# One list of 71 expert tiles instead of two of 63 and 15, with deep weight loads, late result reads and scaling on ScalarE

**Trace summary.** How to read it: one execution, slowest core, us unless ns; L and a number is a source line. 1 busy time by engine, 2 the same in 40 slices (tenths; PEclk the granted TensorE clock), 3 DMA queues, 4 the chain that set the end, 5 groups by cost and what they waited for, 6 DMA issues and landing times.

```text
span 386.4 us, 8021 instructions
## 1 busy us (share of the span) xinstructions
PE 277.4 (72%) x2148; PEld 247.2 (64%) x2148; DVE 276.5 (72%) x513; ACT 219.4 (57%) x659; POOL 190.0 (49%) x186
## 2 busy tenths in 40 slices
PE   4124834756758988988988996998899988888200
PEld 2004724635638986976977985997888877778100
DVE  3779999999999989989988998913000000289996
ACT  3341441444468699589689679566666665656100
POOL 6074006508408737856855874875774444424300
PEclk9999965966959999999999999999999999989755
DMA  7999996111156165246426416616676656795141
GB/s 261 412 412 413 413 406 256 35 34 37 40 138 165 39 160 141 68 108 164 110 85 167 122 58 165 159 50 171 177 204 161 162 139 158 223 316 196 57 166 54
DMA packets 33812, 65.70 MB, mean 170 GB/s; under 512 B 5751, under 2 KB 16333, under 8 KB 33387
## 3 DMA queue, kind: packets, MB, share of 16 engines
q1 hardware_dynamic: 29083, 56.47, 46.9%
q0 software_dynamic: 4544, 8.47, 6.4%
q10 hardware_dynamic: 144, 0.26, 0.2%
HBM read 36.64 MB, written 29.45 MB: 171 GB/s over the span
## 4 chain that ended last, share of the span: by engine, by line
DVE 34%; PE 30%; ACT 13%; issue 10%; SPq 6%; DMA 5%; POOL 2%; ACTq 0%; POOLq 0%
PE pH L804 11%; DVE av L570 8%; PE pY L818 7%; DVE prod L534 5%; ACT h L432 4%; DVE SF L536 4%; PE pO L751 4%; PE pZ L751 4%; SPq L209 3%; DVE prod L680 2%; DMA xg<-xs 2%; DVE prod L683 1%; SPq L250 1%; DVE prob L561 1%; ACT prob L400 1%
## 5 line engine op out<-in xcount | busy, mean ns | idle before, releaser
L337 POOL DMA_INDIRECT yd<-yb,xg x78 | 92.9, 1191 | 86.2 <-ACT yb L440 61.3
L331 POOL DMA_INDIRECT xs<-zrow,row_x x64 | 79.3, 1238 | 70.8 <-DMA xs<-fill 26.5
L432 ACT ACTIVATE h<-pH,w1b 128x128 f32<-128x128 f32 x312 | 89.6, 376 | 39.9 <-PE pH L804 37.5
L804 PE MATMUL pH<-xgT,w1b 128*128 128x128 f32 x624 | 88.5, 286 | 12.2 <-issue 4.4
L804 PEld LDWEIGHTS pH<-xgT,w1b 128*128 128x128 f32 x624 | 78.2, 197 | 21.5 <-issue 17.4
L818 PE MATMUL pY<-w2T,h 128*128 x624 | 84.8, 280 | 7.2 <-ACT yb L440 4.3
L818 PEld LDWEIGHTS pY<-w2T,h 128*128 128x128 f32 x624 | 77.4, 195 | 9.5 <-issue 9.5
L570 DVE TENSOR_TENSOR av<-prob,kk 128x2048 f32<-128x2048 f32 x32 | 72.1, 2314 | 0.3
L653 DVE TENSOR_TENSOR av<-av 128x512 f32<-128x512 f32 x8 | 5.4, 678 | 69.5 <-DMA av<-yd 69.5
L751 PE MATMUL pO<-ident,av 128*128 128x128 f32 x256 | 35.3, 298 | 9.4 <-DVE av L570 9.4
L534 DVE TENSOR_TENSOR prod<-pX,kk 128x4608 f32<-128x4608 f32 x8 | 39.6, 4949 | 2.8 <-ACT kk L386 2.8
(11 more groups left out here) (125 smaller groups left out, 322.2 us busy)
## 6 DMA issues: line engine op xcount, KB each, us to landing
w1b<-in_w1s_dram SPq DMA_DIRECT2D x78, 258.0 KB, 2.8
xs<-fill SPq DMA_DIRECT2D x22, 780.0 KB, 21.2
xg<-xs SPq DMA_DIRECT2D x78, 65.0 KB, 2.3
av<-yd SPq DMA_DIRECT2D x8, 512.0 KB, 4.8
w2T<-in_w2t_dram SPq DMA_DIRECT2D x1, 2048.0 KB, 12.2
xall<-in_x_dram SPq DMA_DIRECT2D x1, 2048.0 KB, 17.3
out_dram<-prod SPq DMA_DIRECT2D x8, 256.0 KB, 2.0
xTall<-in_xt_dram SPq DMA_DIRECT2D x1, 1792.0 KB, 7.7
```

The costliest lines, as they stand in the source:

```text
L331: GP.indirect_dma_start(xs[g], index, zrow[:, c * J + j, t, :], None).then_inc(scattered[c], 16)
L337: GP.indirect_dma_start(yd, index, yb[:, n % NY, :], None, bounds_check=C * 128 * J * TOP - 1, oob_is_err=False).then_inc(y_out[n % NY], 16)
L432: last = A.activation(h[:, n % 2, q], pH[n % 2][:, 128 * q:128 * q + 128], ACT.Gelu, bias=w1b[:, n % NB, FF + q:FF + q + 1])
L804: last = PE.matmul(pH[u][:, 128 * q:128 * q + 128], w1b[:, w, 128 * q:128 * q + 128], xgT[:, u], start=True, stop=True)
```

**Timings so far.**

| what | value |
|---|---|
| median of 3 runs | 387.41 us (387.14 to 388.51) |
| profiled execution | 388.14 us, span 386.4 us |
| busy shares | PE 72%, VectorE 72%, ScalarE 57%, GpSimd 49% |
| VectorE busy in 200 to 250, 250 to 300, 300 to 340 us | 45.29, 4.94, 2.97 us |
| TensorE busy in 250 to 300, 300 to 340, 340 to 360 us | 46.15, 33.80, 17.73 us |
| chain: first slot listed by chunk 6 enters TensorE at | 265.56 us |
| last transposed slot, last `yb` eviction start at | 353.7, 360.2 us |
| chain: address loads (L250) of two slots on SyncE's queue | 259.16 and 261.46 us |
| slots evicted in 340 to 350 us | 3, at a DMA share of 0.97 |
| `yd` to `av` load, 512 KB, median from issue to landing | 4.8 us |
| last VectorE operation on the chain starts, lasts | 383.22, 0.69 us |

**Computes.**

```python
def modulated_linear(x, s, aff_w, aff_b, w, b):      # per batch row
    style = s @ aff_w.T + aff_b
    w_mod = w[None] * style[:, None, :]
    demod = rsqrt(sum(w_mod * w_mod, axis=2) + EPS)
    return einsum('bni,boi->bno', x, w_mod * demod[:, :, None]) + b

def cond(x, s, ...):                  # x (32, 128, 128), s (32, 64)
    kx = modulated_linear(x, s, k_...).reshape(B, N, 16, 8)
    scores = einsum('bnhd,bnjd->bnhj', kx, kx) / sqrt(8)   # heads of one token
    out = einsum('bnhj,bnjd->bnhd', softmax(scores), kx)
    return modulated_linear(out, s, o_...)

def ffn(x, Wr, br, W1, b1, W2, b2, ln_w, ln_b):      # 4096 tokens, E=8, H=128, F=512
    topk_vals, topk_idx = top_k(x @ Wr.T + br, 2)
    topk_w = softmax(topk_vals)
    for e in range(8):
        cw = sum(topk_w * (topk_idx == e), axis=-1)
        out += cw[:, None] * (gelu(x @ W1[e].T + b1[e]) @ W2[e].T + b2[e])
    return layernorm(out + x) * ln_w + ln_b

result = x + ffn(cond(x, cond_512))
```

**Patch.** There is one group: 71 slots, released as tiles fill; the list of chunk 7 is made in two parts, slots 49 to 56 first (tiles that hold rows of earlier chunks come first), 57 to 70 after. Row buffers are 24 instead of 10; the weight buffers are 7, with 15 more in attention's buffers for slots 49 to 63. All result reads are issued after the last slot load; those of chunks 0 to 6 wait for slots 0 to 62 to land, that of chunk 7 for all 71. ScalarE does the scale and bias of the normalisation, VectorE the rest, and the eight `finish` steps run after all eight `total` steps. The fills of `xs` go ahead of the loads of `w2T` and `x`, `xt` is loaded by chunk on ScalarE's queue, and adding `ln_b` to the residual moves from GpSimd to VectorE.

```diff
-    GROUPS = (7, 1)
-    KS = [TOP * J * n + E - 1 for n in GROUPS]
+    K = TOP * J * C + E - 1
+    LISTS = C + 1
+    CAP = C * J
-    NX, NB, NY = 10, 5, 4
+    NX, NB, NY = 24, 7, 4
...
+    def known(r):
+        return K if r == LISTS - 1 else TOP * J * (r + 1) - E + 1
+    release = [min(r for r in range(LISTS) if n < known(r)) for n in range(K)]
+    def chunk_of(r):
+        return min(r, C - 1)
...
+        q = max(q, (chunk_of(release[n]) + 2) * PLACES + START)
...
-        xTall = sb("xTall", [F, B, N])
+        x_in = sb("x_in", [F, 2, J, N])
+        pair = sb("pair", [128, 4 * J * H * H])
...
+        late = [pair[:, n:n + W1B] for n in range(0, 4 * J * H * H - W1B + 1, W1B)]
+        flat = prod[:, :, :, :].rearrange("p j r f -> p (j r f)")
+        late += [flat[:, n:n + W1B] for n in range(0, J * R * F - W1B + 1, W1B)]
+        LATE = next(n for n in range(K) if chunk_of(release[n]) == C - 1)
+        def up_weights(n):
+            if LATE <= n < LATE + len(late):
+                return late[n - LATE], None
+            m = n if n < LATE else n - len(late)
+            return w1b[:, m % NB], m - NB
...
-                load(xTall[:, J:C * J], xt[:, J:C * J], xT_in[1])
-                load(w2T[:, :, :, :], w2t, s["w2_in"])
-                load(xall[:, :, :], x, s["x_in"])
+                load(x_in[:, 1], xt[:, J:2 * J], xT_in[1])
                 sp.wait_ge(s["fill_set"], 1)
...
+                for n in range(0, TILES * W, FILL * W):
+                    m = min(FILL * W, TILES * W - n)
+                    load(whole[:, n:n + m], rows[:, 0:m], s["filled"])
+                load(w2T[:, :, :, :], w2t, s["w2_in"])
+                load(xall[:, :, :], x, s["res_in"])
...
+                def load_slot(n):
+                    p, r = home(n)
+                    sp.wait_ge(s["slots_ready"], r + 1)
+                    sp.wait_ge(scattered[chunk_of(r)], 16 * TOP * J)
+                    if n >= NX:
+                        sp.wait_ge(y_out[(n - NX) % NY], 16 * ((n - NX) // NY + 1))
...
+                    weights, used = up_weights(n)
+                    if used is None:
+                        sp.wait_ge(s["s_ready"], C)
+                        sp.wait_ge(s["av_ready"], C * J)
+                    elif used >= 0:
+                        sp.wait_ge(s["h_ready"], used + 1)
+                    load(weights, w1s[bass.ds(expert * F, F), :], w1_in[n % NX])
...
                 def results_in(c):
-                    if a == 0:
-                        group_landed(sp, g)
+                    last = K if c == C - 1 else TOP * J * (C - 1) + E - 1
+                    for u in range(NY):
+                        sp.wait_ge(y_out[u], 16 * len(range(u, last, NY)))
...
-                for n in range(K):
-                    load_slot(n)
-                    early = n - (SLOT0[-1] + NB + 2)
-                    if 0 <= early < FIRST[-1]:
-                        results_in(early)
+                for n in range(K):
+                    load_slot(n)
+                for c in range(C):
+                    results_in(c)
...
+                def scale_results(c):
+                    act.wait_ge(s["dev_ready"], 1 + c // (C // 2))
+                    for j in range(J):
+                        b = c * J + j
+                        last = A.activation(res[:, c, j], yg[:, c, j, 0], ACT.Identity, scale=y1[:, b], bias=nb[:, b])
+                    last.then_inc(s["scaled"], 1)
...
                 def finish(c):
-                    for j in range(J):
-                        b = c * J + j
-                        last = V.tensor_scalar(out=res[:, c, j], in0=yg[:, c, j, 0], scalar1=y1[:, b], scalar2=nb[:, b],
-                                               op0=ALU.mult, op1=ALU.add)
-                    link(last)
+                    dve.wait_ge(s["scaled"], c + 1)
...
+                def combine():
+                    for c0 in range(0, C, C // 2):
+                        for c in range(c0, c0 + C // 2):
+                            last = total(c)
+                        link(last)
+                        inverse_deviations(c0, c0 + C // 2)
+                    for c in range(C):
+                        finish(c)
...
+                complete_last()
                 list_slots(C - 1)
-                for g in range(G):
-                    combine(FIRST[g], FIRST[g] + GROUPS[g])
+                list_slots(C)
+                for c in range(C):
+                    shift_residual(c)
+                combine()
```

More of the change, by code:

```diff
@@ L41, in adaln_ffn @@
     TOP = 2
-    GROUPS = (7, 1)
-    G = len(GROUPS)
-    FIRST = [sum(GROUPS[:g]) for g in range(G)]
-    CAP = [n * J for n in GROUPS]
-    KS = [TOP * J * n + E - 1 for n in GROUPS]
-    SLOT0 = [sum(KS[:g]) for g in range(G)]
-    K = sum(KS)
+    K = TOP * J * C + E - 1
+    LISTS = C + 1
+    CAP = C * J
     OFFSET = E * (E - 1) // 2
     W = F + 2
-    NX, NB, NY = 10, 5, 4
+    NX, NB, NY = 24, 7, 4
     PLACES, START = 8, 4
@@ L57, in adaln_ffn @@
     NOWHERE = 1.0
[L59 to L69, removed]
+    def known(r):
+        return K if r == LISTS - 1 else TOP * J * (r + 1) - E + 1
+    release = [min(r for r in range(LISTS) if n < known(r)) for n in range(K)]
     def home(n):
-        c = release[n]
-        g, a = group_of(c)
-        return n - SLOT0[g] - TOP * J * a + E - 1, c
+        r = release[n]
+        return n - TOP * J * r + E - 1, r
+    def chunk_of(r):
+        return min(r, C - 1)
     slot_at, q = {}, 0
     for n in range(K):
-        q = max(q, (release[n] + 2) * PLACES + START)
+        q = max(q, (chunk_of(release[n]) + 2) * PLACES + START)
         slot_at[q] = n
@@ L82, in adaln_ffn @@
     LAST = q
-    xs = [nc.dram_tensor(f"xs{g}", ((E * CAP[g] + E - 1) * 128, W), f32, kind="Internal").ap() for g in range(G)]
+    TILES = E * CAP + E - 1
+    xs = nc.dram_tensor("xs", (TILES * 128, W), f32, kind="Internal").ap()
     yd = nc.dram_tensor("yd", (C * 128 * J * TOP, F), f32, kind="Internal").ap()
@@ L122, in adaln_ffn @@
         xT, kT, oT, zT = (sb(n, [F, J, N]) for n in ("xT", "kT", "oT", "zT"))
-        kk = sb("kk", [128, 2, J, 2, F])
+        pair = sb("pair", [128, 4 * J * H * H])
+        kk = pair[:, 0:4 * J * F].rearrange("p (u j a f) -> p u j a f", u=2, j=J, a=2)
+        prob = pair[:, 4 * J * F:8 * J * F].rearrange("p (u j h s) -> p u j h s", u=2, j=J, h=H)
         prod = sb("prod", [128, J, R, F])
         SF = sb("SF", [128, J, 2, H, H])
-        prob = sb("prob", [128, 2, J, H, H])
         mx, rs, rinv = sb("mx", [128, J, H]), sb("rs", [128, J, H]), sb("rinv", [128, J, H])
@@ L136, in adaln_ffn @@
         row_x = sb("row_x", [128, C, TOP, J], i32)
-        region = sb("region", [128, G, E])
-        base = sb("base", [128, 2, E])
+        region = sb("region", [128, E])
+        base = sb("base", [128, C, E])
         ended = sb("ended", [128, E], i32)
-        full = sb("full", [128, C + G, E], i32)
-        first = sb("first", [128, C + G, E])
+        tiled = sb("tiled", [128, E], i32)
+        full = sb("full", [128, LISTS + 1, E], i32)
+        first = sb("first", [128, LISTS + 1, E])
         earlier = sb("earlier", [128, E, 2, E])
@@ L147, in adaln_ffn @@
         found = sb("found", [128, 2])
-        slotno = sb("slotno", [128, C, 2])
-        slot_tab = sb("slot_tab", [128, C, 2], i32)
+        slotno = sb("slotno", [128, LISTS, 2])
+        slot_tab = sb("slot_tab", [128, LISTS, 2], i32)
         W1B = FF + Q
@@ L165, in adaln_ffn @@
         yg = av[:, :, :, :].rearrange("p j h f -> p (j h f)").rearrange("p (c j t f) -> p c j t f", c=C, j=J, t=TOP)
-        res = prod[:, :, :, :].rearrange("p j r f -> p (j r f)")[:, 0:C * J * F].rearrange(
-            "p (c j f) -> p c j f", c=C, j=J)
+        res = yg[:, :, :, 1]
         pX, pO, pZ, pR, pG, pY = (pb(n) for n in ("pX", "pO", "pZ", "pR", "pG", "pY"))
@@ L178, in tiles @@
             return p[:, :].rearrange("p (j n) -> p j n", j=J)
-        names = ["heads_in", "small_in", "norm_in", "b2_in", "b2_kept", "b2_placed", "w2_in", "fill_set", "one_set",
+        names = ["heads_in", "small_in", "norm_in", "b2_in", "b2_kept", "b2_placed", "w2_in", "filled", "fill_set", "one_set",
                  "const0", "const1", "squared", "b2_split", "style_ps", "style_ready", "dsum_ps", "std_ready",
@@ L185, in adaln_ffn @@
                  "slots_ready", "xg_ps", "xgT_ready", "h_ps", "h_ready", "y_ps", "y_ready",
-                 "x_in", "x_shifted", "fin_ready", "out_done", "dve_chain"]
+                 "res_in", "x_shifted", "dev_ready", "scaled", "fin_ready", "out_done", "dve_chain"]
         s = {n: sem(n) for n in names}
         xT_in = [sem(f"xT_in{n}") for n in range(2)]
-        filled = [sem(f"filled{g}") for g in range(G)]
         scattered = [sem(f"scattered{c}") for c in range(C)]
         xg_in = [sem(f"xg_in{n}") for n in range(NX)]
-        w1b_in = [sem(f"w1b_in{n}") for n in range(NB)]
+        w1_in = [sem(f"w1_in{n}") for n in range(NX)]
```

(102 more changed lines are left out.)

6 lines of the change are left out of this document (3 added, 3 removed).

**Predicted.** It took attention on VectorE, then the slots, then VectorE's normalising as bounds; seven slots (17 us) gained, some 3 us given back, a span of 372.5 us, 373.5 us as timed, with 367 to 381 us holding it 8 times in 10.

**Effect.** The edit saved 1.3% of the run time.

| | before | after |
|---|---|---|
| median | 387.89 us (4 runs) | 382.68 us (4 runs, 381.71 to 383.99) |
| ratio | | 0.9869, 95% interval 0.9831 to 0.9906 |
| span of the profiled execution | 386.4 us | 380.0 us |

A forecast was written before the change was run, and what follows sets the result against it.

The forecast's parts named there:

- the forecast's sum: End of kernel: slot 62 landed at 327, first read at 332, finishes done at 370, store 2.5 us, span 372.5 us.
- The first read: Start of the tail: slot 62 landed at 327 us, the first read of results there at 332 us.
- The queue: SyncE's slot loads: 2.3 us to issue a slot, said to be just under the slots' pace.
- Slot 62 itself: Late slots: its result evicted at about 323 us and landed at 327 us.
- The seven slots: Slots after chunk 6's scatter: 29 steps instead of 36, last result evicted at 342.5 instead of 360.2, 17 us gained.
- The attention stretch: Up to about 250 us: VectorE nearly always busy with attention, nothing taken from it, expected to stay.
- The tail from the first total to the end: VectorE's end from 332 us: totals of 2.65 us, eight finishes of 1.43 us to 370, store 2.5; no shorter.
- The last result: End of the slots: last slot enters TensorE at about 336 us, its result evicted at about 342.5 instead of 360.2.
- The strongest way to the slower side: Slots: bunched loads and reads slow them to 3.06 us, 29 steps take 89 us, time about 391 us; slower by over 0.5%: 0.04.

**Why the prediction was right in direction and wrong in size.**

**The main cause.** The kernel ends with one stretch of VectorE, the totals and the finishes, which starts when the first read of the slots' results has landed. That read left later than before (336.1 against 331.25 us), so the gain is the shorter stretch: 37.1 us instead of 48.2. Some 9 us of it (eight finishes of 1.33 instead of 2.48 us) came because ScalarE took the scaling. With the scaling put back on VectorE alone the changed kernel took 390.55 us, 1.0064 times the kernel before (1.0031 to 1.0096): without that part the change loses. The gain is smaller than forecast because the first read was issued 9 us later than the forecast's sum had it.

**The first read.** This is the step of the sum that failed. It was put at about 327 us, the moment at which slot 62 was to have landed; it was issued at 336.1. Two things make up the 9 us. The landing of slot 62, which parts them, is an estimate: its scatter started at 326.80, and 3.76 us, the landing time of that scatter in a run that left out the weight loads of the last 14 slots, puts it at 330.6.

- *The queue, some 5.5 us.* The prediction had SyncE's 2.3 us a slot, and used it only to say that the slots keep their pace. It put nothing for the queue: 22 loads, started at 284.3 when the last chunk's scatter had landed, end at 335.6 (22 times 2.33), and all reads stand behind them. SyncE never waited for slot 62. With the seven reads issued from ScalarE's queue instead, under the same constant of 63, the first left at 330.76 and the kernel took 377.43 us against 382.68. With those 14 weight loads left out, SyncE got to the reads at 330 and the kernel took 374.95 us. The kernel before already showed this term: its first read also stood behind the loads of slot 70 and left at 331.25, 9.15 us after slot 62's scatter had started at 322.10.
- *Slot 62 itself, some 3.6 us.* Its result was evicted at 325.6, not 323, and from there to landing it took some 4.9 us where 4 had been put in. It came late because slot 49 had to wait for the last chunk's scatter, which landed at 284.25. The forecast had the load a little before TensorE would reach the slot at 285, so that little is lost. The load did start then, but the rows were there only at 287.0. TensorE, which takes that slot's rows ahead of slot 48's matmuls, had stood 3.4 us for them, and its granted clock was 0.50 from 288 to 290 us. With the eight scatters of the last chunk issued in one piece, these waits went from 4.0 to 0.6 us, slot 62 was scattered at 322.57 (322.10 in the kernel before), the row of loads and the first read came 4.3 us earlier, and the kernel took 377.87 us.

**The seven slots.** The prediction called them 17 us gained. The last slot did come 16.6 us earlier (344.76 against 361.35), but by the prediction's own sum, which runs through slot 62 and VectorE, they gain nothing: its 13.9 us of span are 3.7 us of earlier first total and 10.2 us of shorter stretch. In both kernels the reads of chunks 0 to 6 wait for the same 63 slots, and the seven removed ones stand behind them. In the kernel before the last slot was off the path: chunk 7's rows were read from 363.50 on, and VectorE took them at 376.20. What the seven slots gave is room for the shorter stretch. The changed kernel wants chunk 7's rows at 361.44. In a run that issued the seven reads ahead of the last three slot loads, VectorE waited for chunk 7, and 5.72 us passed from the last scatter to its total; with a last scatter at 361.35 this puts it at 367.1, an estimate of 5.6 us given back. No run kept 78 slots with the new tail, so this part is not shown.

**The constants 63 and 71.** The reads of chunks 0 to 6 wait for 63 landed slots, that of chunk 7 for all 71. With 71 for every read the first read left at 346.97, and the kernel took 391.5 us. So the 63 is worth about 9 us; only it cannot act at its full worth, because SyncE comes to it about 5 us after it is met.

**What held, and what was luck.** The attention stretch stayed (the scatter of chunk 6 landed at 259.9 instead of 259.1). The tail from the first total to the end was forecast at 40.5 us and took 39.8: totals of 2.65 us, finishes of 1.33 where 1.43 was said, 2.7 for the store. From the first total on the sum was right; the total was put at 332 and came at 340.16. The last result was forecast to be evicted at 342.5 and was at 343.6, but by two errors that nearly cancel: the 3.4 us of waiting were not in it, and the slots from 49 to 70 were then 2.28 us apart instead of 2.45.

**The strongest way to the slower side** was that the slots slow to 3.06 us each. (Three in 10 us, from which this was taken, would be 3.3, and by the prediction's own terms 3.06 adds up to about 390, not 391.) That did not happen: the 22 slot loads of the end went out 2.33 us apart and the results followed at that pace.

**Moving the reads within SyncE's queue is no cure.** Put ahead of the last three slot loads, they went out 3.7 us earlier, but the kernel took 382.12 us, within 1 us of the changed kernel. The rows of slot 68 took 8.07 us to land behind 3.7 MB of reads, the last result came at 358.15, and VectorE waited 6.55 us for the last chunk. The Trainium skill, DMA: Bandwidth & Descriptors, Queues, rings and completion order, says that each DMA engine consumes descriptors in the order of one queue's ring, and goes round between the rings of different queues. Both runs agree: 8.07 us behind the burst in one queue, and a last slot only 1.5 us late with the reads in another. The second run also spread its reads, one for each slot, so the two effects were not separated.

What the deeper row and weight buffers do alone, and the new order of the first loads, was not tried. In neither kernel did SyncE wait for a free buffer in the stretch of slots. In the run without 14 weight loads slots 49 to 70 took 45.2 us against 47.9, so those loads slowed the slots by some 0.1 us each, whether by their issue time or by their bytes.

**What to carry to other kernels.**

When work is removed near the end, ask first whether it lies before or after the wait that starts the last engine's stretch. Here seven slots of 2.4 us lay after it: they could not make that stretch start earlier, only keep its end from waiting once it had become shorter. A wait constant is only as early as the queue that executes it: count the issue time of all that stands ahead in the same queue, from the moment when its own first wait is released. Reads that start a final stretch did best in a queue that was free then, spread out, and not in one burst ahead of small loads that others wait for.

**What the runs showed of the hardware that was not expected.**

SyncE's issue time set when the first read left, in both kernels. With nothing to wait for, a slot's two loads with addresses read from a table took 2.33 us on its queue, and still about 1.8 us with one of the two loads left out while both table reads stayed. A load of 65 KB took 8.07 us to land when seven loads of 512 KB stood ahead of it in the same queue, at a DMA share of 1.01, against a median of 2.4.

The Trainium skill, DMA: Bandwidth & Descriptors, Issuing engines are not separate DMA queues, says that starting transfers from several engines saves only the sequencer's time to start them, "which is usually small relative to the DMA itself". Here that time was not small: 22 slots of it stood ahead of a 4.03 us read, and seven reads moved to ScalarE's queue saved 5.25 us.
